# A kernel of 3691 instructions whose list of stages is put in another order

## The diff under test

Only the string `STAGES` differs. Both lists hold the same stages, each once, and every engine executes the same instructions with the same waits for data. Positions in the list differ from the first line to the last: among others both `stats 0` come at the start; `angles 0` stands ahead of `turn 1 0`; `weigh 0 1` ahead of `u 1 0`; `beta 1` on VectorE precedes `alpha 1` and two `z` on ScalarE; `preload 1` stands ahead of `dt_a 3`, `preload_exp 0` ahead of `ffn 0`; `rope 2 1` and `weigh 2 5` lie between `beta 3` and `angles 3`; `late_query 0` lies between the two halves of the first softmax; and all four `weigh_values` precede `residual 0`.

```diff
--- before.py
+++ after.py
@@ -52,39 +52,30 @@
 
 
 STAGES = """
-stats 0 0; fill 0; fill 1; fill 2; fill 3; fill 4; fill 5; fill 6; fill 7; fill 8; turn 0 0; center_us; turn 0 1; fill 9; fill 10; fill 11; u 0 0;
-u 0 1; stats 0 1; center_bc 0; u 0 2; u 0 3; u 0 4; stats 1 0; center_bc 1; u 0 5; u 0 6; u 0 7; dt_a 0; center_bc 2; dt_b 0; dt_c 0; preload 0;
-alpha 0; beta 0; z 0 0; center_bc 3; z 0 1; z 0 2; sums 0; stats 1 1; z 0 3; stats 2 0; turn 1 0; turn 1 1; angles 0; u 1 0; u 1 1; cosines 0; u 1 2;
-u 1 3; weights 0; u 1 4; u 1 5; stats 2 1; u 1 6; u 1 7; weigh 0 1; weigh 0 2; dt_a 1; weigh 0 3;
-sum 0 1 0; z 1 0; z 1 1; z 1 2; z 1 3; rope 0 0; dt_b 1; sum 0 1 1; turn 2 0; weigh 0 4; preload 1;
-sum 0 2 0; dt_c 1; sum 0 2 1; sum 0 3 0; turn 2 1; u 2 0; alpha 1; beta 1; u 2 1; weigh 0 5;
-sum 0 3 1; u 2 2; sum_out 0 0; sum 0 4 0; turn_own 0 0; rope 0 1; sums 1; band 0;
-sum 0 5 0; u 2 3; turn_own 0 1; weigh 0 6; z 2 0; angles 1; cosines 1; weigh 0 7; weights 1;
-sum 0 5 1; scores 0; z 2 1; u 2 4; sum 0 6 0; sum 0 6 1; weigh 1 1; rope 1 0; weigh 1 2;
-sum 0 7 0; u 2 5; values 0; u 2 6; u 2 7; sum 0 7 1; sum 1 1 0; sum_out 0 1;
-sum 1 1 1; dt_a 2; z 2 2; weigh 1 3; weigh 1 4; sum 1 2 0; dt_b 2;
-sum 1 2 1; z 2 3; weigh 1 5; turn 3 0; preload 2; dt_c 2; turn 3 1;
-sum 1 3 0; alpha 2; beta 2; sum 1 3 1; rope 1 1; u 3 0; u 3 1; weigh 1 6; turn_own 1 0; sum_out 1 0; band 1;
-sum 1 4 0; sum 1 5 0; u 3 2; turn_own 1 1; sums 2; stats 3 0; scores 1; angles 2; u 3 3; states 0; weigh 1 7; stats 3 1; z 3 0;
-sum 1 5 1; band 2; carried 0; z 3 1; cosines 2; sum 1 6 0; weights 2;
-sum 1 6 1; weigh 2 1; sum 1 7 0; sum 1 7 1; ffn_sum 0; u 3 4; turn_y 0; u 3 5; u 3 6; rope 2 0; weigh 2 2; values 1; u 3 7; sum_out 1 1; dt_a 3;
-weigh 2 3; dt_b 3; sum 2 1 0; z 3 2; z 3 3; sum 2 1 1; project 0;
-sum 2 2 0; sum 2 2 1; preload 3; dt_c 3; weigh 2 4; weigh 2 5; rope 2 1; turn_own 2 0;
-sum 2 3 0; alpha 3; beta 3; sum 2 3 1; sum_out 2 0; sum 2 4 0; ffn_weights 0; weigh 2 6;
-sum 2 5 0; sum 2 5 1; turn_own 2 1; weigh 2 7; ffn_in 0; sums 3; scores 2;
-sum 2 6 0; angles 3; cosines 3; weights 3; ffn_center 0; states 1; rope 3 0;
-sum 2 6 1; sum 2 7 0; sum 2 7 1; sum_out 2 1; weigh 3 1; weigh 3 2; values 2; carried 1; ffn_turn 0;
-sum 3 1 0; sum 3 1 1; weigh 3 3; turn_y 1; ffn 0; sum 3 2 0;
-sum 3 2 1; weigh 3 4; weigh 3 5; sum 3 3 0; sum_out 3 0; sum 3 3 1; weigh 3 6; project 1;
-sum 3 4 0; qkv_turn 0; rope 3 1; turn_own 3 0; sum 3 5 0; qkv 0; turn_own 3 1; ffn_turn 1; weigh 3 7;
-sum 3 5 1; sum 3 6 0; sum 3 6 1; band 3; scores 3; sum 3 7 0; ffn_in 1; ffn 1; states 2;
-sum 3 7 1; qkv_turn 1; carried 2; qkv 1; early 0; sum_out 3 1; states 3; turn_y 2; values 3; carried 3; project 2; ffn_turn 2; ffn_in 2; turn_y 3;
-ffn 2; project 3; ffn_turn 3; qkv_turn 2; warm 0; warm 1; ffn_in 3; ffn 3; qkv 2; qkv_turn 3; warm 2; qkv 3; preload_exp 0; warm 3; warm 4; warm 5;
-warm 6; early 1; early 2; warm 7; warm 8; warm 9; warm 10; warm 11; warm 12; warm 13; warm 14; warm 15; warm 16; late_keys 0; soft 0; norm 0; warm 17;
-weigh_values 0; late_query 0; weigh_values 1; soft 1; warm 18; warm 19; warm 20; warm 21; warm 22; weigh_values 2; warm 23; warm 24; warm 25; warm 26;
-warm 27; warm 28; warm 29; warm 30; norm 1; warm 31; warm 32; att_sum 0; warm 33; warm 34; att_sum 1; residual 0; att_sum 2; weigh_values 3;
-last_turn 0; residual 1; last 0; residual 2; last_turn 1; att_sum 3; last 1; residual 3; warm 35; last_turn 2; warm 36; last_turn 3; last 2; last 3;
-warm 37; warm 38; warm 39;
+preload 3; fill 0; stats 0 0; stats 0 1; fill 1; fill 2; fill 3; fill 4; fill 5; fill 6; fill 7; turn 0 0; turn 0 1; fill 8; center_us; fill 9;
+fill 10; fill 11; u 0 0; u 0 1; center_bc 0; stats 1 0; stats 1 1; u 0 2; u 0 3; u 0 4; center_bc 1; u 0 5; u 0 6; u 0 7; dt_a 0; center_bc 2;
+dt_b 0; dt_c 0; z 0 0; z 0 1; z 0 2; alpha 0; beta 0; stats 2 0; center_bc 3; stats 2 1; sums 0; angles 0; turn 1 0; weights 0; cosines 0; z 0 3;
+turn 1 1; weigh 0 1; u 1 0; u 1 1; stats 3 0; u 1 2; u 1 3; sum 0 1 0; u 1 4; u 1 5; sum 0 1 1; weigh 0 2; weigh 0 3; u 1 6; u 1 7; rope 0 0; dt_a 1;
+weigh 0 4; dt_b 1; dt_c 1; sum 0 2 0; sum 0 3 0; beta 1; z 1 0; z 1 1; alpha 1; turn 2 0; z 1 2; z 1 3; sum 0 2 1; weigh 0 5; turn 2 1; rope 0 1;
+sum 0 3 1; preload 0; u 2 0; u 2 1; turn_own 0 0; u 2 2; band 0; sum_out 0 0; sum 0 4 0; sums 1; angles 1; turn_own 0 1; weigh 0 6; u 2 3; u 2 4;
+sum 0 5 0; sum 0 5 1; cosines 1; weigh 0 7; z 2 0; z 2 1; scores 0; u 2 5; u 2 6; rope 1 0; weights 1; values 0; u 2 7; dt_a 2; sum 0 6 0; sum 0 6 1;
+z 2 2; z 2 3; weigh 1 1; weigh 1 2; sum 0 7 0; dt_b 2; turn 3 0; dt_c 2; preload 2; sum 1 1 0; sum 0 7 1; sum 1 2 0; sum 1 1 1; weigh 1 3;
+sum_out 0 1; alpha 2; turn 3 1; u 3 0; u 3 1; sum 1 2 1; turn_own 1 0; beta 2; u 3 2; weigh 1 4; rope 1 1; sum 1 3 0; sum 1 3 1; sum 1 4 0;
+weigh 1 5; turn_own 1 1; weigh 1 6; sum 1 5 0; band 1; sum 1 5 1; scores 1; sum_out 1 0; sums 2; angles 2; stats 3 1; cosines 2; band 2; states 0;
+weights 2; sum 1 6 0; sum 1 6 1; preload 1; u 3 3; carried 0; weigh 1 7; z 3 0; z 3 1; values 1; rope 2 0; u 3 4; u 3 5; weigh 2 1; weigh 2 2;
+turn_y 0; weigh 2 3; ffn_sum 0; u 3 6; u 3 7; sum 1 7 0; sum 1 7 1; dt_a 3; project 0; dt_b 3; sum 2 1 0; sum 2 1 1; sum 2 2 0; alpha 3; weigh 2 4;
+dt_c 3; beta 3; weigh 2 5; rope 2 1; sum 2 2 1; sum 2 3 0; sum 2 3 1; sum_out 1 1; z 3 2; z 3 3; ffn_in 0; weigh 2 6; weigh 2 7; sum_out 2 0;
+sum 2 4 0; turn_own 2 0; sum 2 5 0; sum 2 5 1; sums 3; turn_own 2 1; angles 3; ffn_weights 0; sum 2 6 0; sum 2 6 1; weights 3; cosines 3; scores 2;
+sum_out 2 1; sum 2 7 0; weigh 3 1; sum 2 7 1; weigh 3 2; states 1; ffn_turn 0; ffn_center 0; sum 3 1 0; sum 3 1 1; rope 3 0; carried 1; values 2;
+weigh 3 3; sum 3 2 0; weigh 3 4; weigh 3 5; sum 3 2 1; preload_exp 0; turn_y 1; ffn 0; sum 3 3 0; sum 3 3 1; project 1; weigh 3 6; ffn_in 1;
+sum 3 4 0; sum 3 5 1; qkv_turn 0; sum 3 6 1; turn_own 3 0; sum_out 3 0; rope 3 1; qkv 0; sum 3 5 0; turn_own 3 1; ffn_turn 1; band 3; sum 3 6 0;
+scores 3; ffn 1; weigh 3 7; states 2; sum 3 7 0; sum 3 7 1; qkv_turn 1; carried 2; qkv 1; early 0; sum_out 3 1; states 3; turn_y 2; values 3;
+carried 3; project 2; ffn_in 2; ffn_turn 2; turn_y 3; ffn 2; project 3; ffn_turn 3; qkv_turn 2; ffn_in 3; ffn 3; qkv 2; qkv_turn 3; qkv 3; early 1;
+early 2; late_keys 0; warm 0; warm 1; warm 2; warm 3; warm 4; soft 0; late_query 0; warm 5; warm 6; warm 7; norm 0; weigh_values 0; warm 8; warm 9;
+soft 1; warm 10; warm 11; warm 12; warm 13; warm 14; warm 15; warm 16; weigh_values 1; warm 17; warm 18; norm 1; weigh_values 2; weigh_values 3;
+warm 19; warm 20; warm 21; warm 22; warm 23; warm 24; warm 25; warm 26; warm 27; warm 28; warm 29; warm 30; warm 31; warm 32; warm 33; warm 34;
+warm 35; warm 36; warm 37; warm 38; att_sum 0; att_sum 1; residual 0; att_sum 2; residual 1; last_turn 0; att_sum 3; last 0; last_turn 1; residual 2;
+last 1; residual 3; last_turn 2; last_turn 3; last 2; last 3; warm 39;
 """
```

## The computation

```python
x = x + attn_a(layernorm(x))   # in_proj, B/C/dt/lambda/theta projections, rotated B and C, scan over T, rmsnorm, out_proj
x = x + ffn(layernorm(x))      # x @ (ternary(w) * alpha).T + bias
x = x + attn_b(layernorm(x))   # qkv, 16 heads of 8, attention over the 8 batches at one position, out_proj
x = x + ffn(layernorm(x))

# the scan of attn_a
dt = softplus(scal[:, :, 0] + dt_bias); lam = sigmoid(scal[:, :, 1]); angle = cumsum(dt * scal[:, :, 2], axis=1)
B_proj, C_proj = rope(B_proj, angle), rope(C_proj, angle)
def step(carry, inp):
    h, Bx_prev = carry
    u_t, dt_t, lam_t, Bp_t, Cp_t = inp
    alpha = jnp.exp(dt_t * A_neg)
    beta, gamma = (1.0 - lam_t) * dt_t * alpha, lam_t * dt_t
    Bx_t = u_t[:, :, :, None] * Bp_t[:, :, None, :]
    h = alpha * h + beta * Bx_prev + gamma * Bx_t
    return (h, Bx_t), jnp.einsum('bhpn,bhn->bhp', h, Cp_t)
```

## Baseline

| | before |
|---|---|
| time, median of 2 runs | 213.42 us (202.63 and 224.21) |
| time of the profiled execution | 197.98 us |
| its span, slowest of 8 cores | 196.0 us (194.1 to 196.0) |
| TensorE busy | 181.9 us (93%) |
| VectorE busy | 157.5 us (80%) |
| ScalarE busy | 103.7 us (53%) |
| GpSimd busy | 42.9 us (22%) |
| chain that ended last, by engine | PE 59%, DVE 20%, issue 6%, ACT 5%, POOL 4%, SP's queue 3% |

### Its profile

One profiled execution on the slowest core, in us unless ns is written; L12 is line 12 of the kernel. 1 busy time (PEld: TensorE's weight loads), 2 busy tenths in 40 slices (PEclk: granted clock), 3 DMA queues, 4 the chain that ended last, 5 costly groups with the idle time before them and its releaser, 6 DMA issues.

```text
span 196.0 us, 3691 instructions; the slowest of 8 cores (194.1 to 196.0 us)
## 1 busy us (share of the span) xinstructions
PE 181.9 (93%) x1322; PEld 135.8 (69%) x1322; DVE 157.5 (80%) x377; ACT 103.7 (53%) x217; POOL 42.9 (22%) x72
## 2 busy tenths in 40 slices
PE   7999797999999999999999999969999995699795
PEld 6888386866666856597576468635658894599784
DVE  0355767889999999999997996899994646798993
ACT  3169858699585599563289545421522352241021
POOL 1224031500000000040330084009303016400084
PEclk9999988999999999999999999999999999999999
DMA  5898812000002000002000000200000000000001
GB/s 140 194 281 211 215 26 55 0 3 0 7 1 57 0 2 0 8 4 54 3 0 0 2 12 0 58 0 0 0 3 0 0 3 2 0 5 0 0 2 53
DMA packets 9730, 6.87 MB, mean 35 GB/s; under 512 B 6224, under 2 KB 8688, under 8 KB 9584
## 3 DMA queue, kind: packets, MB, share of 16 engines
q1 hardware_dynamic: 9424, 6.17, 12.8%
q10 hardware_dynamic: 288, 0.47, 0.9%
HBM read 6.25 MB, written 0.28 MB: 33 GB/s over the span
## 4 chain that ended last, share of the span: by engine, by line
PE 59%; DVE 20%; issue 6%; ACT 5%; POOL 4%; SPq 3%; DMA 1%; POOLq 0%; DVEq 0%; ACTq 0%
PE ps L1158 12%; PE ps L1044 6%; PE ps L1046 5%; PE ps L1045 5%; PE ps L1326 4%; DVE wu L361 4%; SPq L396 3%; PE ps L1154 3%; PE ps L1210 3%; PE ps L1209 3%; PE ps L1175 3%; POOL rs L496 2%; PE ps L1111 2%; PE ps L1079 2%; PE ps L1219 2%
## 5 line engine op out<-in xcount | busy, mean ns | idle before, releaser
L1158 PE MATMUL ps<-wu,x_all 128*128 128x512 f32 x96 | 46.0, 598 | 1.2 <-DVE wu L361 1.2
L361 DVE TENSOR_TENSOR wu<-u_buf,packed 128x1024 f32<-128x1024 f32 x28 | 33.6, 1218 | 0.3 <-PE ps L1158 0.3
L1044 PE MATMUL ps<-w_hi,xT_hi 128*128 128x268 f32 (+1 forms) x80 | 30.4, 380 | 1.4 <-issue 0.7
L520 ACT ACTIVATE u_buf<-ps 128x536 f32<-128x536 f32 (+1 forms) x33 | 19.7, 611 | 12.1 <-PE ps L1046 10.7
L1158 PEld LDWEIGHTS ps<-wu,x_all 128*128 128x128 f32 x96 | 16.7, 190 | 13.3 <-issue 11.0
L1046 PE MATMUL ps<-w_hi,xT_lo 128*128 128x268 f32 (+1 forms) x80 | 24.9, 311 | 0.0
L1045 PE MATMUL ps<-w_lo,xT_hi 128*128 128x268 f32 (+1 forms) x80 | 24.8, 310 | 0.0
L520 ACT ACTIVATE z_raw<-ps 128x512 f32<-128x512 f32 (+2 forms) x34 | 14.8, 457 | 18.6 <-PE ps L1251 11.2
L468 POOL TENSOR_SCALAR rstd<-mv 128x4 f32<-128x4 f32 x8 | 3.6, 449 | 78.9 <-DVE mv L737 78.8
L1044 PEld LDWEIGHTS ps<-w_hi,xT_hi 128*128 128x128 f32 x80 | 15.0, 188 | 8.3 <-issue 7.4
L1045 PEld LDWEIGHTS ps<-w_lo,xT_hi 128*128 128x128 f32 x80 | 15.1, 189 | 2.7 <-issue 2.4
(11 more groups left out here) (198 smaller groups left out, 370.0 us busy)
## 6 DMA issues: line engine op xcount, KB each, us to landing
x_all<-x SPq DMA_DIRECT2D x4, 256.0 KB, 5.4
w_raw<-bc_w SPq DMA_DIRECT2D x1, 1024.0 KB, 7.6
alpha_rows<-bounce SPq DMA_DIRECT2D x8, 128.0 KB, 3.5
mask<-mask_in SPq DMA_DIRECT2D x1, 768.0 KB, 9.7
x_all<-x SPq DMA_DIRECT2D x3, 192.0 KB, 6.1
w_raw<-us_w ACTq DMA_DIRECT2D x1, 268.0 KB, 4.5
x_all<-x SPq DMA_DIRECT2D x4, 64.0 KB, 3.9
w_out<-out_w SPq DMA_DIRECT2D x1, 256.0 KB, 4.6
```

Of the source, the lines that this page charges most:

```text
L361: return eng.tensor_tensor(wu[:, k % 3].rearrange("p (a c h e) -> p a c h e", a=2, c=2, e=PD), u, by, ALU.mult)
L520: return act.activation(dst, src, ACT.Copy)
L1044: pe.matmul(dst, hi, w_hi[:, w], start=True, stop=False)
L1158: last = pe.matmul(bank(4 - 2 * c + part), x_all[:, tile_of(q, i), :], wu[:, slot, 512 * part:512 * part + 512], start=i == 1, stop=i == PRE)
```

## A guess before measuring

It took TensorE and VectorE as nearly always busy from 40 to 120 us, leaving only idle time to win. From 200.5 us, -2.6 - 2.7 + 1.3 + 1.3 = -2.7 us gave a forecast of 198.0 us, range 193 to 205 us.

## Measured

Run time went up by 1.7%.

The changed order is slower. Its time is 203.82 us (median of 11 runs, 202.99 to 206.69) against 201.32 us for the kernel before (median of 10), ratio 1.0168 with a 95% interval of 1.0121 to 1.0214. The time lies in the range of the prediction, the direction is the other one.

A forecast was written before the change was run, and what follows sets the result against it.

The forecast's parts named there:

- The order removes no work, so it can win only idle time: Whole kernel: only idle time can be won, at the start, joints between pairs and tail; little between 40 and 120 us.
- Half of the idle time at the start, 2.6 us, is won: Start: VectorE idles 5.15 us in two 10 us stretches; earlier angles, weights and weighing win half, 2.6 us.
- The Exp of dt_a 3 and the shifted-row transfer win 2.7 us: Chain: preload 1 takes a 1.0 us table load earlier, and VectorE work covers the 1.72 us transfer; 2.7 us won.
- beta 1 costs 1.3 us: VectorE at beta 1 waits for ScalarE's two z copies and the Exp table load for alpha 1: about 1.3 us lost.
- The first residual add comes 1.3 us later and the end with it: Tail: the add stands behind the last product and halving, late_query fills a 0.59 us wait; net 1.3 us later.
- The level: Starting time of the sum: 200.5 us taken as undisturbed, between the two times before, 197.98 and 202.63 us.
- The way to the other side that was named: Full middle: VectorE stalls 1.3 us at each of four joints, start wins nothing, about 204.5 us; over 2% slower: chance 0.20.

## Afterwards

### Why the prediction was wrong

**The main cause.** The changed order is slower, by 1.7%, because TensorE's granted clock falls to half on all 8 cores, once around 25 to 40 us and once near 170 us. The mean clock over all cores went from 0.991 to 0.953 and the mean span from 195.8 to 199.6 us. With matmuls of zeros in TensorE's pauses at these two places (thirteen more, and three put back where the order before had them), every other stage and all waits for data of the changed order kept, the clock was 0.990, the mean span 194.6 us, and the kernel 0.8% faster than the one before (ratio 0.9923, 0.9885 to 0.9961).

**"The order removes no work, so it can win only idle time": the step that failed.** From this the forecast added up idle time won and lost, -2.7 us in all. The work is the same, but its price is not: TensorE's busy time rose from 181.9 to 185.2 us with the same matmuls. At full clock the projection matmuls start 0.12 us apart, at half clock 0.22 us, which are the levels of 2.4 and 1.2 GHz. The sum had no term for the clock, none for where the matmuls of zeros stand, and none for alpha 0. At the start the changed order put alpha 0 (the decay factors of the first pair) behind three copies on ScalarE; VectorE waited 1.04 us for it, and TensorE paused for 2.5 us ahead of sums 0 (the first pair's running sums) where it had paused 0.7 us. Near 170 us it took the three zero matmuls away that stood between project 3 and the last qkv; around there TensorE waits four times in either order, 0.5 to 1.5 us each, and with the three back four of eight cores did not fall at all there, two fell for 3.4 us and two still for 6.8 us. The Trainium skill, TensorE: Matmul & The Clock Gate, Part 1, says that "the default state is throttled, and activity releases the throttle"; the trace agrees: on the slowest core TensorE was busy for 5.92 us from 20 to 30 us, the clock was at half from 30.6 to 40.8 us, and it was 0.96 from 40 to 50 us, once the engine was busy throughout.

**"Half of the idle time at the start, 2.6 us, is won": right in kind, over-sized, and lost to the clock.** At full clock the new start does win: from sums 0 to the end of the last sum it took 123.9 to 124.0 us on cores without a fall, against 126.1 us before. With the old order kept up to angles 0 and the new one behind it the stretch took 126.0 us, so the 2.1 us come from the new start. But sums 0 itself came 1.1 us later (26.0 against 24.9 us, median over cores), so that 1.0 us is left in net. Half clock took more than that: 6.8 us of it make the stretch 125.8 us long, 10.2 us 126.5 us, 13.7 us 127.9 to 128.1 us. With alpha 0 alone put back ahead of the copies the ratio was 1.0039 (0.9998 to 1.0080). It shortened the wait and the time at half clock together, so its 2.0 us of mean span cannot be split; five zero matmuls in the same pause, which leave the wait, brought 1.9 us.

**"The Exp of dt_a 3 and the shifted-row transfer win 2.7 us": the waits went, the gain did not come.** The row of 1.28 us was read as load and Exp together, 1.0 us of it load; it is the table load alone, and the Exp of 0.26 us follows it, so the load was worth 1.3 us and the two terms 3.0 us. In the changed order that Exp takes 0.26 us with no table load, and VectorE no longer waits for the rows. But the new middle on the old start needs 126.0 us against 126.1 us: 0.1 us. That these two steps stood on the chain that ended last did not make them worth their length; which wait took their place was not tried.

**"beta 1 costs 1.3 us" (VectorE held up until ScalarE has copied two z tiles and made alpha 1): mis-sized.** VectorE waited 0.55 us for alpha 1 on every core, as its timeline on the slowest core of the changed order shows (in brackets the idle time before):

```profile
52.57 0.17 DVE L803 TENSOR_TENSOR dele<-dele,alpha_own 128x8 f32<-128x8 f32 x1 [0.55 <-ACT alpha_own L571]
```

**"The first residual add comes 1.3 us later and the end with it": right for the add, wrong for the end.** With the zero matmuls in the pauses the add starts 11.3 us after the softmax subtraction on every core, against 10.1 us before: 1.2 us later. But from that subtraction to the last add it took 17.2 us on the six cores whose clock did not fall there, against 17.35 us before: the later start is made good, as the four residuals then have no weighing between them. In the changed order itself the add came 3.2 us later in the profiled execution (189.69 against 186.47 us, core 3), and at half clock the stretch took 18.6 to 19.5 us on seven of eight cores, as 39 zero matmuls stand ahead of the first sum and TensorE came out of them late. There TensorE, which the forecast left off the path, ended the wait. The cost of the tail was the clock's.

**The level.** 200.5 us less 2.7 us is 197.8 us; the forecast says 198.0 us.

**The way to the other side that was named** (VectorE stalling in the full middle, 204.5 us) gave nearly the time, 203.82 us, by luck and not by its reason: with the order of before at both ends, the new middle gave a ratio of 0.9963 (0.9897 to 1.0028).

**What stays open.** The parts do not add. With the order of before from project 3 on, the ratio was 1.0079 (1.0013 to 1.0146); the new tail behind the old order gave 0.9994 (0.9895 to 1.0093), no loss that can be seen, but from three executions only. Three zero matmuls put back in the tail raised the mean clock to 0.966 and cut the mean span by 2.0 us, but the ratio stayed at 1.0175 (1.0102 to 1.0248). The time is that of the slowest core, and two cores still fell for 6.8 us in the tail; yet the median of its executions, 202.51 us, is close to those of the three other partial edits on the same chip (201.99 to 202.74 us; 200.88 us before), so whether it gained less than they did is open. Why the same program falls on one core and not on another was not tried.

### What to carry to other kernels

When stages are put in another order, look at every place where TensorE pauses, and at the granted clock of the stretch behind it on all cores, before counting idle time as free: here the same order gained 1.4 us of mean span with its pauses filled (194.6 against 196.0 us) and lost 3.8 us without (199.6 against 195.8 us). Matmuls whose result nobody reads are part of the schedule, and they belong where the engine would pause, not in a block behind it. With eight cores the slowest one sets the time, so a fix has to be looked at on every core: with three zero matmuls put back, two of the three longest cores were those whose clock still fell for 6.8 us near 173 us.

### What the hardware showed unexpectedly

The granted clock differed among cores that ran one program in one execution: with three zero matmuls put back, cores had a mean clock from 0.949 to 0.979 and spans from 195.4 to 200.1 us, and the two run nearly in the same order. Over the runs that the comparisons use, the mean clock of 0.953 stands for 2 x (1 - 0.953) x 199.6 = 18.8 us at half speed per core, that of 0.991 for 3.5 us; the span grew by 3.8 us, a quarter of the difference of 15.3 us. That VectorE carried the path through much of that time would explain so low a share, and is only argued. With the pause at the start filled and nothing else changed, four cores fell for 13.7 us from 162 to 164 us on, where the changed order had 6.8 us on seven cores and 10.2 us on one; why is not shown.
